# Decoder layer with experts on one core: the four transposed tiles of the next batch stand one in a unit

**Trace summary.** The page is one execution under the profiler, slowest core; times in us unless marked ns, Lnnn a source line. Parts: engine busy times, 40 slices in busy tenths (PEclk is TensorE's granted clock), DMA queues, the critical chain, the costliest instruction groups (busy, mean ns, idle before and its releaser), DMA issues.

```text
span 1613.4 us, 23141 instructions
## 1 busy us (share of the span) xinstructions
PE 1397.1 (87%) x7536; PEld 1139.5 (71%) x7536; DVE 1294.5 (80%) x2377; ACT 1045.1 (65%) x2411; POOL 1137.9 (71%) x613
## 2 busy tenths in 40 slices
PE   3655789999999989899989899986579998998996
PEld 1213678877888978788878788874367676776784
DVE  4898688998888998888989899898548577486575
ACT  3888466766666767667657666664458567577474
POOL 1335489888889987789988799998576266266263
PEclk8777889999999999999999999998799999999998
DMA  5485636667856675765666765675342122112121
GB/s 166 151 292 205 187 93 172 172 153 170 215 150 138 173 178 155 210 150 126 177 189 168 188 161 123 159 188 107 113 143 79 27 94 77 59 60 65 31 68 60
DMA packets 130313, 225.50 MB, mean 140 GB/s; under 512 B 11704, under 2 KB 61376, under 8 KB 128656
## 3 DMA queue, kind: packets, MB, share of 16 engines
q1 hardware_dynamic: 120400, 188.36, 36.9%
q0 software_dynamic: 9792, 35.66, 14.2%
HBM read 145.99 MB, written 77.99 MB: 139 GB/s over the span
## 4 chain that ended last, share of the span: by engine, by line
PE 40%; DVE 23%; issue 12%; POOL 11%; ACT 8%; DMA 5%; SPq 1%; POOLq 0%; DVEq 0%; ACTq 0%
PE banks L607 10%; PE banks L609 9%; PE banks L608 9%; POOL act_buf L1976 5%; DVE negmax L1118 3%; PE banks L1522 3%; DMA x_lo<-scratch_xs 3%; PE banks L1523 2%; PE banks L1524 2%; DVE state L1178 2%; DVE prob L1132 2%; DVE banks L423 1%; DVE banks L2051 1%; DVE qT_lo L1108 1%; ACT banks L944 1%
## 5 line engine op out<-in xcount | busy, mean ns | idle before, releaser
L1311 POOL TENSOR_TENSOR state<-state,Cn 128x1024 f32<-128x1024 f32 x100 | 244.9, 2449 | 74.9 <-DVE state L1178 74.0
L1976 POOL TENSOR_TENSOR act_buf<-act_buf,wb 128x512 f32<-128x512 f32 x128 | 165.5, 1294 | 172.3 <-ACT act_buf L1882 170.2
L1286 POOL TENSOR_TENSOR state<-dtu_sb,Bn 128x1024 f32<-128x1024 f32 x103 | 249.1, 2419 | 27.3 <-DMA Bn<-scratch_bc 25.5
L1178 DVE TENSOR_TENSOR_SCAN state<-banks,state 128x512 f32<-128x512 f32 x206 | 249.8, 1213 | 2.6 <-ACT banks L998 1.8
L998 ACT ACTIVATE banks<-dt_sb,negA 128x512 f32<-128x512 f32 x256 | 177.1, 692 | 91.0 <-DVE state L1178 72.7
L607 PE MATMUL banks<-x_hi,w_hi 128*128 128x512 f32 (+1 forms) x512 | 190.1, 371 | 47.1 <-DVE qT_lo L1108 13.3
L609 PE MATMUL banks<-x_hi,w_lo 128*128 128x512 f32 (+1 forms) x512 | 180.8, 353 | 0.0
L608 PE MATMUL banks<-x_lo,w_hi 128*128 128x512 f32 (+1 forms) x512 | 180.3, 352 | 0.0
L607 PEld LDWEIGHTS banks<-x_hi,w_hi 128*128 128x128 f32 x512 | 103.0, 201 | 68.6 <-issue 27.8
L2051 DVE TENSOR_TENSOR banks<-banks,act_buf 128x512 f32<-128x512 f32 x136 | 94.3, 694 | 49.9 <-POOL act_buf L1976 26.1
L2041 DVE TENSOR_TENSOR hid_lo<-banks,hid_hi 128x512 fp32r<-128x512 f32 x136 | 93.7, 689 | 46.2 <-ACT hid_hi L1894 44.3
(11 more groups left out here) (226 smaller groups left out, 4592.8 us busy)
## 6 DMA issues: line engine op xcount, KB each, us to landing
scratch_y<-state POOLq DMA_DIRECT2D x52, 512.0 KB, 5.9
x_hi<-scratch_xs SPq DMA_DIRECT2D x32, 512.0 KB, 5.8
x_lo<-scratch_xs SPq DMA_DIRECT2D x32, 512.0 KB, 9.2
Cn<-scratch_bc SPq DMA_DIRECT2D x64, 256.0 KB, 3.8
Bn<-scratch_bc SPq DMA_DIRECT2D x64, 256.0 KB, 4.1
scratch_acc<-acc_sb SPq DMA_DIRECT2D x64, 256.0 KB, 2.1
wb<-scratch_wT SPq DMA_DIRECT2D x64, 256.0 KB, 3.3
acc_sb<-scratch_acc SPq DMA_DIRECT2D x48, 256.0 KB, 3.1
```

Source lines behind the costliest of these rows:

```text
L1178: nc.vector.tensor_tensor_scan(row, dA[:, :], row, 0.0, ALU.mult, ALU.add) \
L1286: nc.gpsimd.tensor_tensor(ring(k), dtu[:, 2 * h:2 * h + 2, :], Bn[:, state % NB, :].unsqueeze(1).broadcast_to([P, 2, T]), ALU.mult).then_i ...
L1311: nc.gpsimd.tensor_tensor(to, ring(k), Cn[:, state % NB, :].unsqueeze(1).broadcast_to([P, 2, T]), ALU.mult).then_inc(S["gated"], 1)
L1976: nc.gpsimd.tensor_tensor(act_[:, N % 3, :], act_[:, N % 3, :], wb[:, E % 3, :], ALU.mult) \
```

**Timings so far.**

- time, median of 3 runs: 1614.33 us (1612.6 to 1616.82)
- profiled execution, span: 1613.4 us
- TensorE matmul busy: 1397.1 us (87%)
- VectorE busy: 1294.5 us (80%)
- GpSimd busy: 1137.9 us (71%)
- ScalarE busy: 1045.1 us (65%)

**Task.**

```python
x = _layernorm(x + attention(x))                 # 4 x 512 rows of 512, differential attention
x = _layernorm(x + selective_scan(ctx_1024, x))
x = _layernorm(x + ffn(x))
# ffn, x2 is (2048, 512):
shared = x2 @ sw1.T * _sqrelu(x2 @ swg.T) @ sw2.T
xl = x2 @ Wdown.T                                # 128 wide
probas = sigmoid(x2 @ Wg.T)                      # 16 experts, top 8, renormalised, times 2.5
for e in range(16):
    ye = xl @ rw1[e].T * _sqrelu(xl @ rwg[e].T) @ rw2[e].T
    acc = acc + w_dense[:, e:e + 1] * ye
out = shared + acc @ Wup.T
```

**Modification.** The four x2T pieces of the next batch stand in units 30 to 33 on TensorE and 28 to 31 on ScalarE and VectorE. The gate products stay in unit 33, now behind the fourth tile.

```diff
@@ TensorE (PE_AT)
-    29: (("x2T", 0), ("x2T", 1), ("x2T", 2),),
-    31: (("x2T", 3),),
-    33: (("gate0", 0),),
+    30: (("x2T", 0),),
+    31: (("x2T", 1),),
+    32: (("x2T", 2),),
+    33: (("x2T", 3), ("gate0", 0),),
@@ ScalarE (ACT_AT)
-    27: (("norm2", 0), ("norm2", 1), ("norm2", 2), ("norm2", 3), ("x2T", 0), ("x2T", 1),),
-    28: (("x2T", 2),),
-    30: (("x2T", 3),),
+    27: (("norm2", 0), ("norm2", 1), ("norm2", 2), ("norm2", 3),),
+    28: (("x2T", 0),),
+    29: (("x2T", 1),),
+    30: (("x2T", 2),),
+    31: (("x2T", 3),),
     33: (("gate0", 0),),
@@ VectorE (DVE_AT)
-    27: (("x2T", 0), ("x2T", 1),),
-    28: (("x2T", 2),),
-    29: (("x2T", 3),),
+    28: (("x2T", 0),),
+    29: (("x2T", 1),),
+    30: (("x2T", 2),),
+    31: (("x2T", 3),),
```

**Outcome.** New time over old: 0.9975, so close to no change.

| | median | runs |
|---|---|---|
| before | 1614.37 us | 13 (1610.58 to 1620.3) |
| after | 1609.64 us | 13 (1605.85 to 1614.51) |

The ratio is 0.9975, with a 95% interval of 0.9963 to 0.9987: some 4 to 5 us.

A forecast was written before the change was run, and what follows sets the result against it. TensorE was taken to pace the experts where the change acts. Three handovers were to gain 8.5 us at full clock, less about 2.5 us for each clock fall in one or two, leaving 5.5 us: 1608.8 us, range 1604.5 to 1613.5.

The forecast's parts named there:

- the wait for the norms: Third handover, TensorE: stays nearly whole, 1.0 to 3.1 us, since unit 30 needs unit 28's relu, which stands behind the norms.
- The direction, the time and the range: Whole kernel: 1608.8 us, 1604.5 to 1613.5; faster by over 0.3% 0.57, within 0.3% 0.38, slower 0.05.
- two round trips of a tile go and others come: Handover: 1.4 us waits before second and third tiles go; 0.6 to 0.7 us idle three times and the gate's come.
- From a tile's start to the next up-projection: Handover: 0.64 us to the cast, 0.5 to the relu, 0.6 for it, so 1.7 us.
- from the fourth tile to the gate: Gate products right behind the fourth tile: round trip some 2.1 us, 1.7 to 1.9 of it idle.
- The source of the gain: Handovers: two round trips taken away; before, the clock at 0.50 also slowed the transposes and the first matmuls after them.
- The sum at full clock: Third handover, unit 29's up-projection end to gate: 18.9 us before, 16.5 after; 8.5 us gained over three handovers.
- What the clock takes back: After the norms, likely in one or two handovers, the clock still falls: about 2.5 us back each, leaving 5.5 us.
- The way to the other side: Clock low in all three handovers and longer, relays and gate round trip nearer 1 and 3 us: 1617 us.

**Why the prediction was right in direction and size, and where its steps missed.**

The main cause of the gain is TensorE's clock. In the three handovers, each taken from the up-projection of unit 29 to the first gate matmul, the granted clock was 0.82, 0.76 and 0.83 before and 1.00, 0.91 and 0.91 after. With the two levels 0.50 (1.2 GHz) and 1.00 (2.4 GHz) that is about 24 us at the half clock before and 7 us after. When the old order's idle time is filled with matmuls that nothing reads, the clock stays at 1.00 and the round trips stay as long as they were, and the three stretches go from 60.64 to 52.80 us. With the wait for the norms filled, the new order's go from 55.62 to 53.64 us, also at 1.00. So the half clock cost 7.84 us before and 1.98 us after, 5.86 us saved; at full clock the new order is 0.84 us longer; the net is 5.02 us in the profiled executions, against a measured ratio of 0.9975 (0.9963 to 0.9987), from 1614.37 to 1609.64 us.

- **The direction, the time and the range: held.** 1608.8 us was forecast, in 1604.5 to 1613.5; the measured time is 1609.64 us. The ratio's point lies just under the bound of 0.3%: faster by more than that had been called likelier than within it.
- **That two round trips of a tile go and others come: right.** Before the second and third tile TensorE idled 1.40 us each time; after, it idles some 0.45 us behind a tile for the relu that stands behind the tile's cast, and 1.40 us ahead of the gate. From a tile's start to the next up-projection the trace has 1.77 us (1481.82 to 1483.59), where 1.7 was forecast; from the fourth tile to the gate 2.00 us (1488.36 to 1490.36), where 2.1 was. The wait for the norms, forecast to stay at 1.0 to 3.1 us, is 1.01 us in the first handover and 0.93 + 1.88 us in the third.
- **The source of the gain: half seen.** The prediction put the removed round trips first and the low clock beside them. It took the time before from the trace, half clock included, and the time after at full clock, without saying how much of the difference was the clock. At full clock the waits that came cost 0.84 us more than those that went.
- **The sum at full clock: too good.** For the third handover, from the end of the up-projection to the gate, 16.5 us were forecast. With the wait for the norms filled it is 17.2 us (18.56 less the 1.36 us of the up-projection; 17.0 if counted, like the 18.9 us forecast from, from the end of its last matmul). An up-projection that starts after a wait takes 1.49 us to the tile behind it (1483.59 to 1485.08), and one that starts without takes 1.36 (1489.80 to 1491.16 in the old order); the sum had four of them at the lower price, some 0.5 us together. Between a tile and the next up-projection TensorE loses 0.7 us, three times 2.1 us, where 1.9 us were summed. The waits for the norms and ahead of the gate, 3.2 and 1.6 us from start to start, came out near the 3.1 and 1.8 of the sum. Over the three handovers 8.5 us were to be gained at full clock, and 7.0 were (60.64 less 53.64): 2.0 us in the first and 3.1 in the second, where some 3 were forecast for each, and 1.9 in the third, where 2.4 were.
- **What the clock takes back: number right, price too high.** It was to fall in one or two handovers for about 2.5 us each; it fell in two, for 0.98 and 1.01 us. Each fall lasted about 3.5 us, and while it lasted the wait for the relu vanished: the next up-projection started without one at 1480.31. This error and the one above nearly cancel: 8.5 - 3.0 was forecast (5.5 us were left), 7.0 - 2.0 was measured. That the total came out so close was in part luck.
- **The way to the other side** (the clock low in all three handovers and longer, the waits behind the tiles near 1 us and a gate round trip near 3): none of it came. Its direction was sound, as the kernel hangs on the clock: three tiles together but one unit later, with the clock low in all three handovers, took 1615.21 us, ratio 1.0001 (0.9987 to 1.0014). So the later start alone gains nothing.

Why does the clock stay up longer in the new order? Between its waits stand three to nine matmuls of 0.23 us, where between the old ones stood four short transposes; and behind a tile it waits 0.45 us where the old order waited 1.40. No run parted these two, so which of them keeps the clock up is not shown.

What the tile ahead of the gate costs was run alone: with only the fourth tile moved there the kernel took 1618.87 us, ratio 1.0029 (1.0015 to 1.0043). So of its own this part of the change is a loss, about 1.3 us a handover, which the rest makes good.

The clock's behaviour in rows, from the first handover before (the tiles, then the windows around them):

```profile
1258.04 0.66 PE L1552 MATMUL banks<-ident,x 128*128 128x128 f32 x4 [1.17 <-ACT x L1594]
1260.10 1.12 PE L1552 MATMUL banks<-ident,x 128*128 128x128 f32 x4 [1.40 <-DVE x2T_lo L1651]
1262.62 1.11 PE L1552 MATMUL banks<-ident,x 128*128 128x128 f32 x4 [1.40 <-DVE x2T_lo L1651]
```

```profile
1258.00:1260.00 2.00, 0.66 (x4) 0.42 (x4) 0.65 (x1) 0.59 (x1) 0.00 (x0) 0.96 0.18 55
1260.00:1262.00 2.00, 1.12 (x4) 0.72 (x4) 0.17 (x2) 0.75 (x2) 0.00 (x0) 0.50 0.00 0
```

TensorE idled 1.17, 1.40 and 1.40 us with four transposes after each wait, and the granted clock went from 0.96 to 0.50 before the second tile was through. After, in the same handover, with one wait of 1.01 us and then 0.44, 0.44, 0.44 and 1.40 us among up- and down-projections, it stayed at 1.00. The Trainium skill, page "TensorE: Matmul & The Clock Gate", Part 1, says of the gate that "the default state is throttled, and activity releases the throttle"; the same page of the Trainium skill, under "HAM oscillation", tells of a kernel whose clock fell again in every wait between its bursts of matmuls. This case's traces agree: before, the clock fell in each of the three handovers (0.82, 0.76 and 0.83 on average), and with the waits filled in none (1.00).

**What to carry to other kernels.**

A handover in which TensorE waits several times in short order, with only small transposes between, should be priced twice: the waits, and the matmuls behind them at the half clock; here the second was 7.84 us in 60.64. Shorter waits spread among full units of matmuls can pay though the work takes no less time at full clock (here 0.84 us more), and the granted clock of the stretch, not the idle time, shows it. To tell the two apart, fill the idle time with matmuls whose result nothing reads, and compare both orders at full clock.

**What the runs showed of the hardware that was not expected.**

Idle time filled with unread matmuls made the old order, by the medians, faster than the changed one: 1605.95 against 1609.64 us, with 66 matmuls more in the program. Their ratios to before, 0.9935 to 0.9966 and 0.9963 to 0.9987, just touch. The windows of that run have the granted clock at 1.00 in all three handovers with TensorE busy for 51.80 of 52.80 us.

The clock fell here without any long wait. In the first handover of before the longest was 1.40 us, with only four transposes between one wait and the next, and the clock stood at 0.50 for some 6.7 us. The changed order has a wait just as long there, ahead of the gate, behind an up-projection and a tile, and the clock did not move.
